# A layered single-core kernel: three stages reordered (state-space scan with its decays in PSUM, gated delta's fills moved, the top-8 experts' first weight splits moved)

### Which function is being tuned?

```python
# gated delta (block 1): 16 heads, chunks of 128 tokens in the kernel
mixed = silu(causal_conv4(x @ W_qkv)); q, k, v = split(mixed); q, k l2-normed
S = S * exp(g_t);  delta = (v_t - k_t S) * beta_t;  S = S + k_t delta;  o_t = q_t S
o = o * silu(x @ W_z);  o = o * rsqrt(mean(o*o) + EPS) * norm_weight;  return o @ W_out
# state-space scan (block 3): 256 channels, 16 states, 4 sequences of 512 tokens
delta = softplus(dt @ W_dt.T + b_dt);  A_bar = exp(delta * A)
h = A_bar_t * h + delta * B_t * x_t;  y_t = sum_n h[:, n] * C_t[n];  return y + x * D
# experts (blocks 6 and 8): 32 experts, top 8 by softmax
probs = softmax(x @ gate_w);  w, sel = top_k(probs, 8);  w = w / sum(w)
out = sum over the chosen experts e of w_e * ((silu(x @ w_gate[e]) * (x @ w_up[e])) @ w_down[e])
```

### Which lines change?

Scan: the decay is written to two PSUM banks instead of three SBUF buffers, and the scan of a unit is two instructions of 512 columns, one for each channel half; all products with C are made on VectorE; TensorE spreads the row of B for unit g + 4 ahead of its wait for the product of unit g; ScalarE makes the decays of the next unit ahead of the copy of B; the step sizes of the next sequence and the closing transposes use one PSUM bank, spread over more units. Gated delta: the order of the next head's projections changes so that the keys of all four chunks and the sums for the norm end in the last chunk; the output sums 0 and 1 of the head before leave the front part of a head and stand, with the other six, between the inverse levels; the factor of the outputs is made later. Top-8 experts: the two first splits leave the layer norm's block and stand at the head of GpSimd's stream in the next block, as does the copy of the rows; the bf16 copy of the choice goes from VectorE to ScalarE.

```diff
 # top-8 experts: layer norm's aside, then the block behind it
-                for i in range(2):
-                    high, low = part_of(i)
-                    pool.wait_ge((s.even_in, s.odd_in)[i], 16)
-                    nc.gpsimd.tensor_copy(high, raw[:, i, :]).then_inc(s.piece_high, 1)
-                    pool.wait_ge(s.piece_high, i + 1)
-                    nc.gpsimd.tensor_tensor(low, raw[:, i, :], high, ALU.subtract)
...
-                for i in range(2, 3 * GROUPS):
+                for i in range(3 * GROUPS):
                     high, low = part_of(i)
...
-                    if t == 0 and n == 0 and g > 0:
-                        pe.wait_ge(s.piece_ready, 3 * g)
+                    if t == 0 and n == 0:
+                        pe.wait_ge(s.piece_ready, 3 * g + 2)
...
+                act.wait_ge(s.picked, 1)
+                nc.scalar.activation(chosen_b[:, :, :], chosen[:, :, :], ACT.Copy).then_inc(s.chosen_ready, 1)
...
 # scan: TensorE, ScalarE, VectorE
+                    if g + 4 < UNITS:
+                        spread_b(g + 4)
...
-                    wait_read(pe, g)
+                    pe.wait_ge(s.read_ready, g + 1)
                     for k in range(KD):
...
-                    if g + 4 < UNITS:
-                        spread_b(g + 4)
...
-                    nc.scalar.activation(decay[:, g % 3, 0:BANK], delta[:, b % 2, 0:BANK], ACT.Exp,
-                                         scale=a_neg[:, 0, n:n + 1])
...
+                    if g >= 1:
+                        act.wait_ge(s.scanned, KD * (g - 1) + k + 1)
+                    nc.scalar.activation(psum[:, DECAY_BANK + k, :], delta[:, b % 2, k * BANK:(k + 1) * BANK], ACT.Exp,
+                                         scale=a_neg[:, k, n:n + 1]).then_inc(s.decay_ready, 1)
...
-                    if by_pool(g):
-                        c_out(g)
+                    if g + 1 < UNITS:
+                        decay_out(g + 1, 0)
+                        decay_out(g + 1, 1)
                     if g + 3 < UNITS:
                         b_out(g + 3)
-                    if g + 2 < UNITS:
-                        decay_out(g + 2)
...
-                    nc.vector.tensor_tensor_scan(state[:, g % 3, :], decay[:, g % 3, :], drive[:, g % 3, :],
-                                                 0.0, ALU.mult, ALU.add).then_inc(s.state_ready, 1)
+                    for k in range(KD):
+                        dve.wait_ge(s.decay_ready, KD * g + k + 1)
+                        now = slice(k * BANK, (k + 1) * BANK)
+                        ins = nc.vector.tensor_tensor_scan(state[:, g % 3, now], psum[:, DECAY_BANK + k, :],
+                                                           drive[:, g % 3, now], 0.0, ALU.mult, ALU.add)
+                        ins.then_inc(s.scanned, 1)
...
-                    if g > 0 and not by_pool(g - 1):
+                    if g > 0:
                         read_out(g - 1)
...
 # gated delta: TensorE
-                    else:
-                        keys(h, 2)
-                        pe.wait_ge(s.logs_read, h + 1)
-                        out_fill(h - 1, 0)
-                        pe.wait_ge(s.mean_ready, h)
-                        keys(h, 3)
-                        out_fill(h - 1, 1)
...
-                    if h > 0:
-                        out_fill(h - 1, 2)
+                    if h + 1 < H:
+                        project(h + 1, 2)
...
-                        out_fill(h - 1, 3)
+                        out_fill(h - 1, 0)
...
                         if h + 1 < H and ch == 3:
-                            pe.wait_ge(s.silu_done, BATCH * (h + 2))
-                            keys(h + 1, 0)
-                            keys(h + 1, 1)
+                            norm_sums(h + 1, 3)
...
+                    if h + 1 < H:
+                        pe.wait_ge(s.silu_done, BATCH * (h + 2))
+                        for g in CH:
+                            keys(h + 1, g)
+                        pe.wait_ge(s.logs_read, h + 2)
                     power(h, NCHUNK - 1)
...
 # gated delta: VectorE
-                    if h > 0:
-                        add_out(h - 1, 0)
                     lower_t_out(0)
-                    if h > 0:
-                        add_out(h - 1, 1)
                     lower_t_out(1)
                     if h > 0:
+                        factor_mean(h - 1)
```

More of the change, by code:

```diff
@@ L1006, in _ @@
                 step(nc.vector.reciprocal(total[:, :], total[:, :]))
[L1007 to L1010, removed]
+                nc.vector.tensor_scalar(chosen[:, :, :], rest[:, :, :], 0.0, None, ALU.is_lt).then_inc(s.picked, 1)
+                step(nc.vector.scalar_tensor_tensor(out=weight[:, :, :], in0=rest[:, :, :], scalar=0.0, in1=prob[:, :, :],
+                                                    op0=ALU.is_lt, op1=ALU.mult))
                 step.settle()
@@ L1150, in project, with step_sizes @@
                 def project(b):
-                    if b > 1:
-                        pe.wait_ge(s.added, 2 * (b - 1))
+                    if b > 2:
+                        pe.wait_ge(s.added, 2 * (b - 2))
+                    if b > 0:
+                        pe.wait_ge(s.sides_ready, KD * b)
                     for q in range(KD):
-                        mm = nc.tensor.matmul(psum[:, y_bank(b, 0), :], wx[:, q, :],
-                                              normed_t[:, q, b * BANK:(b + 1) * BANK],
+                        mm = nc.tensor.matmul(psum[:, FRONT, :], wx[:, q, :], normed_t[:, q, b * BANK:(b + 1) * BANK],
                                               start=(q == 0), stop=(q == KD - 1))
                     mm.then_inc(s.xp_psum, 1)
[L1160 to L1167, removed]
+                def step_sizes(b, k):
+                    if k == 0:
+                        pe.wait_ge(s.dt_ready, b + 1)
+                        pe.wait_ge(s.both_ready, b + 1)
+                    else:
+                        pe.wait_ge(s.sides_ready, KD * b + 1)
+                    nc.tensor.matmul(psum[:, FRONT, :], wdt[:, k * P:(k + 1) * P], dt_in[:, :], start=True, stop=True)\
+                        .then_inc(s.pre_psum, 1)
                 def spread_b(g):
@@ L1178, in spread_c, with turn @@
                     if g >= 2:
-                        wait_read(pe, g - 2)
-                    nc.tensor.matmul(psum[:, 1 + g % 2, :], pick[:, N + g % N, :], both[:, g // N % 2, :],
+                        pe.wait_ge(s.read_ready, g - 1)
+                    nc.tensor.matmul(psum[:, C_BANK + g % 2, :], pick[:, N + g % N, :], both[:, g // N % 2, :],
                                      start=True, stop=True).then_inc(s.spread_c, 1)
[L1183 to L1188, removed]
+                def turn(b, j):
+                    if j == 0:
+                        pe.wait_ge(s.y_ready, KD * (b + 1))
+                        if b + 1 < BATCH:
+                            pe.wait_ge(s.sides_ready, KD * (b + 2))
+                    else:
+                        pe.wait_ge(s.added, 2 * b + 1)
+                    for i in (2 * j, 2 * j + 1):
                         for k in range(KD):
-                            mm = nc.tensor.transpose(psum[:, bank, (i % 2) * D + k * P:(i % 2) * D + (k + 1) * P],
+                            mm = nc.tensor.transpose(psum[:, FRONT, (i % 2) * D + k * P:(i % 2) * D + (k + 1) * P],
                                                      y_t[:, k, i * P:(i + 1) * P], c.ident[:, :])
-                        if i % 2 == 1:
-                            mm.then_inc(s.turned, 1)
+                    mm.then_inc(s.turned, 1)
                 project(0)
-                steps(0)
+                step_sizes(0, 0)
+                step_sizes(0, 1)
                 for g in range(3):
@@ L1212, in _ @@
                         spread_c(g + 2)
-                    if g + 4 < UNITS:
-                        spread_b(g + 4)
[L1215 to L1221, removed]
+                    if b + 1 < BATCH:
+                        if n == 0:
+                            project(b + 1)
+                        if n == 2:
+                            step_sizes(b + 1, 0)
+                        if n == 4:
+                            step_sizes(b + 1, 1)
+                    if b > 0 and n == 8:
+                        turn(b - 1, 0)
+                    if b > 0 and n == 10:
+                        turn(b - 1, 1)
+                turn(BATCH - 1, 0)
+                turn(BATCH - 1, 1)
             @block.scalar
@@ L1230, in split, with sides, mag_exp, mag_log @@
                     act.wait_ge(s.xp_psum, b + 1)
-                    nc.scalar.activation(both[R:P, b % 2, :], psum[R:P, y_bank(b, 0), :], ACT.Copy)\
-                        .then_inc(s.high_ready, 1)
+                    nc.scalar.activation(both[R:P, b % 2, :], psum[R:P, FRONT, :], ACT.Copy).then_inc(s.high_ready, 1)
                     if b > 0:
[L1234 to L1240, removed]
-                        act.wait_ge(s.sum_ready, b)
```

(138 more changed lines are left out.)

188 lines of the change are left out of this document (87 added, 101 removed).

### Where does the old version spend its time?

How to read it: one execution, slowest core, us unless ns; L and a number is a source line. 1 busy time by engine, 2 the same in 40 slices (tenths; PEclk the granted TensorE clock), 3 DMA queues, 4 the chain that set the end, 5 groups by cost and what they waited for, 6 DMA issues and landing times. The chain is left out here.

```text
span 4417.0 us, 60221 instructions
## 1 busy us (share of the span) xinstructions
PE 3643.7 (82%) x23246; PEld 3064.2 (69%) x23246; DVE 2585.0 (59%) x4877; ACT 1492.8 (34%) x2734; POOL 1012.6 (23%) x714
## 2 busy tenths in 40 slices
PE   3899999999999999774555565886999969859998
PEld 3888888888888888662222454775888846548887
DVE  3566666666666666445767633443566655546665
ACT  2444445445444444333433332222111124421111
POOL 2122222222222221126767413004011020040100
PEclk7899999999999999886877786876999979969999
DMA  2000000000000000130000225541000043210000
GB/s 77 22 26 26 29 27 26 32 30 26 26 27 26 26 26 12 38 98 26 0 0 0 79 79 144 137 113 55 8 22 8 1 119 109 64 61 8 20 3 20
DMA packets 125467, 185.05 MB, mean 42 GB/s; under 512 B 47456, under 2 KB 93952, under 8 KB 121024
## 3 DMA queue, kind: packets, MB, share of 16 engines
q1 hardware_dynamic: 122112, 172.81, 13.4%
q0 software_dynamic: 3072, 8.39, 0.6%
HBM read 132.72 MB, written 47.14 MB: 41 GB/s over the span
## 5 line engine op out<-in xcount | busy, mean ns | idle before, releaser
L3592 DVE SCALAR_TENSOR_TENSOR conv<-psum,w_conv,conv 128x511 f32<-128x511 f32 (+2 forms) x576 | 424.5, 746 | 132.0 <-ACT conv L3479 118.4
L974 ACT ACTIVATE silu<-psum 128x512 f32<-128x512 f32 x192 | 114.8, 598 | 763.9 <-PE psum L911 763.9
L1208 PE MATMUL psum<-read,ident 128*128 128x512 f32 x256 | 176.8, 828 | 166.3 <-DVE read L1361 106.4
L1044 DVE TENSOR_TENSOR product<-silu,psum 128x512 f32<-128x512 f32 x192 | 131.8, 687 | 310.6 <-ACT silu L974 309.2
L1353 DVE TENSOR_TENSOR_SCAN state<-decay,drive 128x1024 f32<-128x1024 f32 x64 | 213.4, 3339 | 94.2 <-ACT decay L1273 87.4
L933 PE MATMUL psum<-downh,hiddenl 128*128 128x256 f32 x768 | 221.6, 289 | 25.0 <-DVE x L1034 16.4
L3479 ACT ACTIVATE conv<-psum,w_conv 128x512 f32<-128x512 f32 x192 | 130.9, 683 | 320.7 <-PE psum L3218 320.3
L3201 POOL TENSOR_TENSOR state<-state,gates 128x512 f32<-128x512 f32 x48 | 50.4, 1051 | 790.3 <-PE psum L3437 790.3
L1208 PEld LDWEIGHTS psum<-read,ident 128*128 128x128 f32 x256 | 59.3, 252 | 240.5 <-DVE read L1361 122.0
L1316 POOL TENSOR_TENSOR drive<-delta_x,b_row 128x1024 f32<-128x1024 f32 x64 | 200.2, 3133 | 90.4 <-ACT b_row L1257 89.9
L933 PE MATMUL psum<-downh,hiddenh 128*128 128x256 f32 x768 | 219.8, 286 | 0.0
(11 more groups left out here) (574 smaller groups left out, 10062.1 us busy)
## 6 DMA issues: line engine op xcount, KB each, us to landing
log_rows<-L_attn_a_rows SPq DMA_DIRECT2D x16, 1024.0 KB, 4.7
normed<-L_attn_a_rows SPq DMA_DIRECT2D x16, 1024.0 KB, 4.9
ks<-L_attn_a_stack_k SPq DMA_DIRECT2D x32, 448.0 KB, 7.0
raw<-L_ffn_experts SPq DMA_DIRECT2D x16, 768.0 KB, 4.5
L_attn_a_stack_k<-flat_k SPq DMA_DIRECT2D x24, 392.0 KB, 6.1
qs<-L_attn_a_stack_q SPq DMA_DIRECT2D x32, 280.0 KB, 5.8
qs<-L_attn_b_stack_q SPq DMA_DIRECT2D x32, 256.0 KB, 4.5
ks<-L_attn_b_stack_k SPq DMA_DIRECT2D x32, 256.0 KB, 4.9
```

The source lines that it names most:

```text
L974: nc.scalar.activation(silu[:, u % 2, :], psum[:, u % 2, :], ACT.Silu).then_inc(s.silu_ready, 1)
L1044: step(nc.vector.tensor_tensor(now, silu[:, u % 2, :], psum[:, 2 + u % 2, :], ALU.mult))
L1208: mm = nc.tensor.matmul(psum[:, y_bank(b, k), :], c.ident[:, :], read[:, g % 3, k * BANK:(k + 1) * BANK], start=(n == 0), stop=(n == N - 1))
L3592: ins = nc.vector.scalar_tensor_tensor(out=conv[:, h % 2, u, back:SEQ], in0=psum[:, unit_bank(h, u), 0:SEQ - back], scalar=w_conv[:, u % 3 ...
```

### How fast was the old version?

| | |
|---|---|
| time, median of 3 runs | 4402.95 us (4401.99 to 4451.68) |
| the profiled execution: its own time / its span | 4418.77 us / 4417.0 us |
| gated delta, a stretch of it (300 to 1000 us): TensorE busy / granted clock | 662.30 of 700 us / 0.95 |
| scan, its stretch (2060 to 2450 us): TensorE, VectorE, ScalarE, GpSimd busy / granted clock | 223.73, 275.07, 146.79, 274.49 of 390 us / 0.78 |
| scan instructions: shortest, median, longest; first and last start | 2276, 3330, 4359 ns; 2062.7 and 2441.3 us |
| matmuls that sum the scan's products: shortest, median, longest | 590, 697, 1222 ns |
| waits of TensorE in gated delta (800 to 1200 us, nearly four heads): for the small inverse / for the masked keys | 11.6 / 4.3 us |

### Faster or slower?

Run time went down by 3.3%.

The kernel after takes 4266.18 us (median of 4 runs, 4252.24 to 4275.97) against 4402.47 us: ratio 0.9667, 95% interval 0.9622 to 0.9712, about 136 us less. The profiled execution took 4252.24 us, its span is 4250.5 us. The forecast was 4263 us.

The account below looks back on a forecast made before the run. No scan engine was full; cutting the waits should leave VectorE bounding that stage, with TensorE 95% busy in gated delta. 125 + 20 + 5 = 150 us, held back to 140 less: 4263 us, range 4205 to 4325.

Parts of the forecast that it names:

- 125 us from the scan: Scan stage: 64 units go from 5.9 to 3.9 us each, about 125 us less.
- 20 us from the experts: Top-8 experts: without the two splits the router starts about 10 us earlier in each of two blocks, 20 us less.
- 5 us from gated delta: Gated delta: keys and logs come some 3 us earlier; over 15 heads 5 us less, plus or minus 25.
- 10 us held back for nothing: Whole kernel: a little held back for stalls not counted, taking the sum of 150 us to 140 us less.
- waiting in a ring: Scan: it waits for decays, behind a row of B that TensorE spreads only after an older unit's sum; the change cuts this.
- The step on the scan's duration: Scan: with the decay in PSUM, near its shortest measured 2.28 us, 2 x 1.15 us, plus a product of 1.19 us.
- the other branch: Scan: if it stays at 3.39 us, or TensorE's sums and spreads bound, a unit takes about 4.7 us, gain 75 us.
- The stalls: Scan: stalls at the changes of sequence take a unit from about 3.6 to 3.9 us.
- The reading that the small inverse's wait would not move: Gated delta: the front part's 3.9 us wait a head moves little, since two output sums of 1.7 us leave the gap.

### Why was the prediction right in its time, and only partly in its mechanism?

The main cause of the 136 us is the scan, where VectorE and GpSimd no longer hold each other up. Its stage went from 378.6 to 232.5 us. With everything as in the kernel after, but the decays in SBUF, a half scan takes 2.169 us instead of 1.208, the stage 351.2 us and the kernel 4382 us instead of 4266. So 119 of the 146 us hang on the decays being in PSUM. They are had only in the new order, though: with the decays in PSUM and the old order the stage takes 580.9 us, and with the new order alone, put into the kernel before, 346.0 us.

1. *The time.* 4263 us was forecast and 4266 measured. That the sum came so near is in part luck, because its terms missed in opposite directions: 125 us from the scan (measured 146), 20 us from the experts (17 to 18 on the timeline), 5 us from gated delta (23 us lost, with an interval of 10 to 37, when that part is put into the kernel before by itself), and 10 us held back for nothing. 146 + 18 - 23 = 141, near the 136 measured.

2. *The step on the scan's mechanism.* The prediction put the cost on waiting in a ring: decays behind a copy of B, behind a spread, behind an older sum. The ring is there, but the order alone, put into the kernel before, saved only 33 us of the stage (38 us of the kernel), not the 100 us that its waits suggested. VectorE's waits fell by 55 us, from 107 to 52, but its scan went from 3.34 to 3.71 us, 23 us in 64 scans, and GpSimd's drive from 3.13 to 3.61 us: over 40% of the saved waiting came back as longer instructions. As long as the scan reads both its inputs from SBUF, a scan and a GpSimd instruction hold each other up (in the kernel before a scan with nothing beside it took 2.28 us, one with a GpSimd instruction beside it 3.45), and a wait of one engine is in part the time in which the other can run freely.

3. *The step on the scan's duration.* The prediction expected 2 x 1.15 us in PSUM, because the product, with one operand in PSUM, was not slowed by GpSimd. That held: 2 x 1.208 us, with the product at 1.198 us. What was mis-sized is the other branch, "if the scan stays at 3.39 us the gain is 75 us". With the decays in SBUF and the new order, the scan does not stay: two halves take 4.34 us and the stage gains 27 us. The 3.39 us had been read in a stage with gaps, and were too few for the same stage without them.

4. *The stalls.* 3.9 us a unit were forecast, with some 0.3 us of it for stalls at the changes of sequence, and 232.5 / 64 = 3.63 us measured. Those stalls (the small waits of VectorE) are some 10 us in the whole stage, 0.2 us a unit.

5. *The order is a condition.* With the decays in PSUM there is one bank for each half, so a decay has one unit of lead. With the spread of B moved back behind the sum the stage takes 279.1 us, with the copy of B moved ahead of the decays as well 580.9 us. The gain is thus not a sum of two parts: the place without the order gives a kernel of 4598.5 us, slower than before. That all products with C now run on VectorE was not tested by itself; with it, the new order and the decays in SBUF the stage takes 351.2 us, with the new order and every fourth product still on GpSimd 346.0 us, so that no gain of it shows without the decays in PSUM.

6. *The experts.* The router waits 5.96 us for the block ahead of it instead of 15.34, and nothing much takes it back: from the transposes to the first down matmul 51.8 and 52.3 us against 61.5 and 60.9. That term was right, though the time of that part alone (ratio 0.9967, 0.9925 to 1.0009) is too noisy to show it.

7. *Gated delta.* The reading that the small inverse's wait would not move was right: 54.1 us in 14 heads before, 53.6 after. That 5 us would still be gained, within 25 either way, was wrong: done alone in the kernel before, this part costs 23 us (10 to 37), just past that margin. The step that failed is that the term counted only waits, and put what the matmuls themselves take at nothing. The waits for the masked keys (17.1 us) and for the right side (7.7 us) went, but at the same granted clock of 0.95 a head takes 105.9 us, as before (105.8): its 728 matmuls take 100.9 us instead of 99.8. And some heads run at a granted clock of 0.89 and take 112.4 us: four or five of the 14 behind the first in each of the five traces with gated delta's new order; in the three with its old order it is one, none and three (111.5 to 114.7 us, at 0.88 to 0.91). So the time from the first to the last turn of an inverse is 1636 to 1643 us in the five, at a granted clock of 0.93 or 0.94 between 200 and 1700 us, and 1609, 1625 and 1640 us in the three, at 0.95, 0.95 and 0.94. Heads with a low clock are thus not peculiar to the new order. Whether it makes them more frequent, because TensorE waits less, and why the same matmuls take 1.1 us more at the same clock, was not isolated.

### What carries over to other kernels?

When VectorE and GpSimd both stream from SBUF, look first at whether the same instruction has a shortest time well under its median (2276 against 3330 ns for the scan), and whether the short ones are those with no GpSimd instruction beside them; if so, moving one operand of the VectorE instruction to PSUM can be worth more than a new order by itself (119 us of the stage against 33 here). Do not price the waits of such a stage as if they could simply be deleted: with the order alone 23 of 55 us of saved waiting turned into longer scans. And a buffer that shrinks to one unit of lead must have its producer first in its engine's stream, or the same place turns into a loss (4598.5 us against some 4400).

### What was not expected of the hardware?

The price of taking turns was larger than the mean of the kernel before showed. A half scan of 512 columns took 1.19 us at least and 3.37 us at most with its decay in SBUF, and 1.19 to 1.23 us with its decay in PSUM; GpSimd's drive took 2.96 us in the one case and 2.36 us in the other. Also, the matmuls that sum the products took 843 ns on the mean with the decays in SBUF and 656 ns in the kernel after: in the shorter stage, where TensorE was busy 180 of 240 us, the granted clock was 0.94, against 0.77 in the longer one, where it was busy 234 of 360 us.

```profile
2080.00:2320.00 240.00, 180.17 (x426) 79.02 (x426) 226.45 (x209) 142.37 (x217) 162.62 (x70) 0.94 0.00 0
```

```profile
2080.00:2440.00 360.00, 233.72 (x430) 98.80 (x430) 350.72 (x210) 144.05 (x217) 206.55 (x70) 0.77 0.00 0
```

Both rows are of the windows view, first the kernel after and then the one with its decays in SBUF, with the granted clock third from the end. No run here held that clock fixed, so what it added to the gain is not told apart; VectorE, not TensorE, set the pace in both.
